# Graph attention layer: every message multiplied on ScalarE, spread rows for unused slots, a written-out mixing step and the clear on VectorE

### Which function is being tuned?

```python
xn = layernorm(x)                               # x: 6250 x 256, 206250 edges (src, dst)
h = (xn @ W).reshape(n, 4, 64)
h_l, h_r = (a_l * h).sum(-1), (a_r * h).sum(-1)
e = leaky_relu(h_l[row] + h_r[col], 0.2)        # row = src, col = dst
att = softmax of e over the edges of one row
gnn = segment_sum(att[:, :, None] * h[col], row)
x = x + gnn + linear_attention_mix(xn)
x = x + experts(layernorm(x))                   # 8 experts, the best 2 of each token
```

### What was edited?

Four edits. In the attention loop the messages of all four tiles of a group are multiplied on ScalarE, and VectorE's part of them is gone. The clear of `acc` moves from GpSimd, in the stage before the loop, to VectorE, behind the first row masks. The step that adds the mixing result to X, a hardware loop over 49 tiles with a wait behind each operation, is written out, with the product of the next tile issued ahead of the addition of this one. Unused slots get columns that differ by partition and position in place of one common column; this adds two operations on the keys and splits a third.

```diff
-                pool.memset(keys_b, LARGEST).then_inc(constants_made, 1)
+                pool.iota(keys[:].bitcast(I32), pattern=[[1, SW]], base=0, channel_multiplier=32).then_inc(constants_made, 1)
...
+                c.tick(dve.tensor_single_scalar(pad_cols, keys[:, 0:LW].bitcast(I32), (1 << COLBITS) - 1, ALU.bitwise_and))
+                c.link(dve.tensor_single_scalar(keys_b.bitcast(I32), keys[:].bitcast(I32), IDLE, ALU.bitwise_or))
...
-                c.tick(dve.tensor_single_scalar(base_i, base_i, (P << COLBITS) + PADCOL, ALU.bitwise_or))
+                c.tick(dve.tensor_single_scalar(base_i, base_i, P << COLBITS, ALU.bitwise_or))
...
-                c.link(dve.tensor_tensor(keys_b[:, EC:EC + LW].bitcast(I32), idle_i, base_i.to_broadcast([P, LW]), ALU.bitwise_or))
+                c.link(dve.tensor_tensor(idle_i, idle_i, base_i.to_broadcast([P, LW]), ALU.bitwise_or))
+                c.link(dve.tensor_tensor(keys_b[:, EC:EC + LW].bitcast(I32), idle_i, pad_cols, ALU.bitwise_or))
...
-            with dve.Fori(0, NT) as t:
-                c.turn(t, 2)
...
-                c.link(dve.scalar_tensor_tensor(y, y, n2[:, bass.ds(t, 1)], gout, ALU.mult, ALU.mult))
-                c.link(dve.tensor_tensor(xt, xt, y, ALU.add))
-            c.done(NT)
+            c.straight()
+
+            def scaled(t):
+                y = qkv[:, t, HID:HID + D]
+                return c.tick(dve.scalar_tensor_tensor(y, y, n2[:, t:t + 1], gout, ALU.mult, ALU.mult))
+
+            made = scaled(0)
+            for t in range(NT):
+                before, made = made, scaled(t + 1) if t + 1 < NT else None
+                c.need(before)
+                dve.tensor_tensor(X[:, t, :], X[:, t, :], qkv[:, t, HID:HID + D], ALU.add)
+            c.done(1)
...
-                pool.memset(acc[:], 0.0).then_inc(cleared, 1)
...
-                        for k in range(VT, GT):
+                        for k in range(GT):
                             t = g * GT + k
                             for h in range(HEADS):
                                 act.activation(heads[:, t, h, 0:HD], heads[:, t, h, 0:HD], ACT.Copy,
-                                               scale=heads[:, t, h, HD:HP]).then_inc(S["last_messages_made"], 1)
+                                               scale=heads[:, t, h, HD:HP]).then_inc(S["messages_made"], 1)
...
-                def messages(n, u, g):
-                    heads = heads_of(u)
-                    if g == 0:
-                        wait(dve, "exp_made", n + 1)
-                    t = g * GT
-                    dve.tensor_tensor(heads[:, t:t + VT, :, 0:HD], heads[:, t:t + VT, :, 0:HD],
-                                      heads[:, t:t + VT, :, HD:HP].broadcast_to([P, VT, HEADS, HD]), ALU.mult).then_inc(S["messages_made"], 1)
...
                 row_masks(0)
+                dve.memset(acc[:], 0.0).then_inc(S["acc_cleared"], 1)
...
-                        wait(pe, "messages_made", n * GP + g + 1)
-                        wait(pe, "last_messages_made", (n * GP + g + 1) * HEADS * (GT - VT))
+                        wait(pe, "messages_made", (n * GP + g + 1) * HEADS * GT)
```

More of the change, by code:

```diff
@@ L174, in binning_and_nodes @@
     ONE = 1 << 30
-    LARGEST = 131071.9921875 - (8191 - PADCOL) * 2.0 ** -7
+    IDLE = 0x47FFE000
     ABY = 24
@@ L200, in binning_and_nodes @@
         idle_i = carve(LW, I32)
+        pad_cols = carve(LW, I32)
         bits_i = carve(PBITS, I32)
@@ L206, in binning_and_nodes @@
         giota = carve(NG)
-        block_row, changes = carve(NG), giota
+        block_row, changes = partner.rearrange("p u c -> p (u c)")[:, 0:NG], giota
         start_col = carve(1)
@@ L789, in _ @@
             c.done(1)
-            with dve.Fori(0, NT) as t:
-                c.turn(t, 2)
-                y = qkv[:, bass.ds(t, 1), HID:HID + D].rearrange("p a c -> p (a c)")
-                xt = X[:, bass.ds(t, 1), :].rearrange("p a c -> p (a c)")
-                c.link(dve.scalar_tensor_tensor(y, y, n2[:, bass.ds(t, 1)], gout, ALU.mult, ALU.mult))
-                c.link(dve.tensor_tensor(xt, xt, y, ALU.add))
-            c.done(NT)
+            c.straight()
[8 more added lines that the diff above has]
+            c.done(1)
         @block.tensor
@@ L890, in attention @@
     BT = GP * GT
-    VT = GT // 2
     LANES = HEADS * GP
@@ L911, in attention @@
             ps_last = [pb(s2, f"ps_last{i}", [P, 512]) for i in range(GP)]
-            turned, last_turned, chain, cleared, ranks_made, breaks_made, kept = (sem(n) for n in (
-                "keys_turned", "last_turned", "slot_chain", "acc_cleared", "ranks_made", "breaks_made", "ranks_stored"))
+            turned, last_turned, chain, ranks_made, breaks_made, kept = (sem(n) for n in (
+                "keys_turned", "last_turned", "slot_chain", "ranks_made", "breaks_made", "ranks_stored"))
             block = s2.enter_context(nc.Block())
-            @block.gpsimd
-            def _(pool):
-                pool.memset(acc[:], 0.0).then_inc(cleared, 1)
             @block.sync
@@ L1001, in attention @@
                      ["ranks_in", "in_row_t_made", "left_copied", "hr_copied", "hr_turned", "so_far_made", "in_group_made", "left_spread", "top_turned", "slot_chain2",
-                      "below_made", "extras_made", "exp_made", "in_row_turned", "in_row_kept", "messages_made", "last_messages_made", "summed", "row_chain", "delta_made",
+                      "below_made", "extras_made", "exp_made", "acc_cleared", "in_row_turned", "in_row_kept", "messages_made", "summed", "row_chain", "delta_made",
                       "scale_made", "carried", "part_made", "acc_added", "ready", "finish_chain"])
@@ L1164, in add_sums @@
                     wait(dve, "acc_added", (m - 1) * HEADS)
+                    if not isinstance(m, int) or m == 0:
+                        wait(dve, "acc_cleared", 1)
                     dve.tensor_tensor(part[:, g % 2], ps_sum[:, g, 0:TW].rearrange("p (h c) -> p h c", h=HEADS),
@@ L1190, in step @@
                             add_sums(n - 1, g)
-                        messages(n, u, g)
                         if exists(n + 1):
```

### Where does the old version spend its time?

The page is one execution under the profiler, slowest core; times in us unless marked ns, Lnnn a source line. Parts: engine busy times, 40 slices in busy tenths (PEclk is TensorE's granted clock), DMA queues, the critical chain, the costliest instruction groups (busy, mean ns, idle before and its releaser), DMA issues. The chain is left out here.

```text
span 4517.1 us, 69549 instructions
## 1 busy us (share of the span) xinstructions
PE 2557.7 (57%) x15043; PEld 2018.8 (45%) x15043; DVE 3139.2 (69%) x8102; ACT 1939.8 (43%) x5940; POOL 2094.9 (46%) x2038
## 2 busy tenths in 40 slices
PE   0011166522666666666666666666663505999996
PEld 0011133311444444444444444444442504999996
DVE  7999977545666666666666666666665745888885
ACT  3000022231545455554545555455552114777774
POOL 0000000004777777777777777777772062222221
PEclk9965578565777877777777777777776557999998
DMA  2000000003454454444444444444455525777775
GB/s 71 0 0 0 12 24 28 6 0 108 131 129 129 133 129 133 128 130 131 127 133 128 132 129 128 134 128 132 127 123 52 200 88 163 212 212 214 210 209 166
DMA packets 257578, 516.07 MB, mean 114 GB/s; under 512 B 57276, under 2 KB 163590, under 8 KB 255568
## 3 DMA queue, kind: packets, MB, share of 16 engines
q0 software_dynamic: 107616, 268.44, 25.0%
q1 hardware_dynamic: 140784, 234.70, 16.1%
q10 hardware_dynamic: 8960, 11.04, 0.7%
HBM read 452.74 MB, written 66.75 MB: 115 GB/s over the span
## 5 line engine op out<-in xcount | busy, mean ns | idle before, releaser
L1050 POOL DMA_INDIRECT rows<-table,indices x1808 | 1801.1, 996 | 576.5 <-issue 546.4
L1251 PE MATMUL ps_sum<-rows,keys 128*128 128x265 f32 x3616 | 1118.6, 461 | 249.4 <-ACT rows L1078 243.8
L1251 PEld LDWEIGHTS ps_sum<-rows,keys 128*128 128x128 f32 x3616 | 779.6, 227 | 487.8 <-ACT rows L1078 212.8
L1078 ACT ACTIVATE rows<-rows 128x64 f32<-128x64 f32 x3616 | 908.2, 338 | 0.0
L918 POOL MEMSET acc<- 128x12740 f32 x1 | 10.7, 10715 | 1033.3 <-POOLq L477 1033.3
L1113 DVE TENSOR_TENSOR_SCAN ps_hr<-lane_breaks,ps_hr 16x512 f32<-16x512 f32 x113 | 137.5, 1217 | 503.0 <-PE ps_hr L1227 503.0
L1172 DVE SCALAR_TENSOR_TENSOR acc<-acc,scale,part 128x65 f32 x1808 | 400.9, 282 | 73.9 <-DVE part L1165 23.1
L1661 POOL DMA_INDIRECT sums<-acc,token_i x112 | 179.4, 1602 | 551.6 <-DVE acc L1736 524.9
L1239 PE MATMUL ps_turned<-identb,in_row_t 128*128 128x128 bf16 x1808 | 230.6, 268 | 286.3 <-DVE rows L1136 205.3
L1074 ACT ACTIVATE keys<-ps_turned 128x512 f32<-128x512 bf16 x452 | 265.7, 588 | 259.6 <-PE ps_turned L1239 259.4
L1165 DVE TENSOR_TENSOR part<-ps_sum,scale 128x260 f32<-128x260 f32 x452 | 193.7, 429 | 231.4 <-issue 229.8
(11 more groups left out here) (331 smaller groups left out, 4070.4 us busy)
## 6 DMA issues: line engine op xcount, KB each, us to landing
acc<-in_L_ffn_W_dram SPq DMA_DIRECT2D x112, 1024.0 KB, 5.6
ranks<-ranks_kept SPq DMA_DIRECT2D x113, 512.0 KB
rows<-table,indices POOLq DMA_INDIRECT x1808
in_slots<-zero SPq DMA_DIRECT2D x8, 1806.0 KB, 21.6
acc<-in_slots SPq DMA_DIRECT2D x56, 258.0 KB
table<-acc ACTq DMA_DIRECT2D x49, 130.0 KB, 1.9
sums<-X SPq DMA_DIRECT2D x7, 896.0 KB, 9.9
X<-in_x_dram SPq DMA_DIRECT2D x6, 1024.0 KB
```

The costliest lines, as they stand in the source:

```text
L1050: pool.indirect_dma_start(rows[:, u, t, 0:TW], None, table, bass.IndirectOffsetOnAxis(indices[:, u, t:t + 1], 0)).then_inc(S[f"gathered{u} ...
L1078: act.activation(heads[:, t, h, 0:HD], heads[:, t, h, 0:HD], ACT.Copy, scale=heads[:, t, h, HD:HP]).then_inc(S["last_messages_made"], 1)
L1251: ins = pe.matmul(ps_sum[:, g, 0:TW + HEADS + 1], in_row[:, g * GT + k, :], rows[:, u, g * GT + k, 0:TW + HEADS + 1], start=(k == 0), stop ...
```

### How long did it take before?

| | us |
|---|---|
| median of 3 runs (lowest to highest) | 4517.96 (4517.01 to 4525.3) |
| time of the profiled execution | 4519.01 |
| its span | 4517.1 |
| busy VectorE / TensorE / GpSimd / ScalarE | 3139.2 / 2557.7 / 2094.9 / 1939.8 |

### What was predicted before the run?

The prediction took the 113-step loop as the bound, with GpSimd's gathers and ScalarE's cycle nearly even. It summed 4518 + 745 (loop) - 46 (ahead of it) = 5217 us and predicted 5215 us, range 5120 to 5330.

### Faster or slower?

Slower: a run takes 14.4% more time than it did.

The changed kernel takes 5170.08 us in the median (5166.47 to 5171.89, 4 runs), the kernel before 4519.65 us beside it (4517.01 to 4525.3). The ratio is 1.1436, 95% interval 1.1416 to 1.1456: 650 us slower.

What follows compares the result with a forecast made beforehand.

Steps and rivals of the forecast that it cites:

- Two bounds nearly even before, GpSimd's issue of gathers and ScalarE's cycle: In the 113-step loop before the change: GpSimd's gather issue takes 20.8 us a step, ScalarE's cycle 21.2 us.
- The head of 9.5 us cannot overlap the messages: In each loop step: the next logit copy stands behind the messages in ScalarE's order, so 9.5 us adds to the groups.
- that it might shrink: In each loop step: if the 9.5 us head shrinks a little, a step becomes 27.7 us rather than 28.0.
- Four groups of 4.6 us: ScalarE in each loop step: a group becomes 0.60 + 4.02 = 4.6 us, the four 18.5 us.
- No time between the groups in which ScalarE waits for TensorE: In the four groups of each loop step: with eight more messages each, ScalarE has no wait for TensorE left.
- The step of 28.0, or 27.7 for the sum: Whole loop step: 9.5 + 18.5 = 28.0 us, or 27.7, against 21.1; +6.6 us, times 113, +745 us.
- VectorE's freed time lies outside the path: In the loop: one VectorE multiplication less per group does not shorten the head; no size was given.
- Ahead of the loop -46 us: Before the loop: mixing step -41 us, shift -10 us, new operations on the keys about 2 us; together -46 us.
- the written-out mixing step: Ahead of the loop: 49 tiles go from 1.79 us each to about 0.95, product and addition overlapping; -41 us.
- The clear of `acc` on VectorE: Around the loop's start: the clear falls into VectorE's wait for the first gathers, so it adds no time.
- the slowing of the gathers that was left open: At the first gathers: the clear on VectorE may slow their issue by some microseconds.
- A lower clock: In the loop: a thinner load may lower TensorE's granted clock and lengthen the head, pulling the time upward; no size given.

### Why was the prediction right, and which of its terms were off?

The main cause is that ScalarE takes the messages in its own program order, in a cycle that was already as long as a step of the attention loop. The cycle is a logit copy, a head (from the logit copy to the first mask copy, the copy of the matrix that says which slot belongs to which row) and four groups of one mask copy and their messages. It was predicted that doubling ScalarE's messages would lengthen a step by 6.6 us. With the messages moved alone, the kernel of before went from 4524.34 us, measured beside it, to 5228.63 us and its step from 21.03 to 27.28 us; the whole change has a step of 27.29 us and takes 5170.08 us, where 5215 were predicted, within 5120 to 5330.

The growth of 6.26 us a step can be added up from ScalarE's timelines over the 112 steps. The 32 more messages start 0.239 us apart, 7.6 us. They fill 1.7 us in which ScalarE had waited for TensorE between the groups, and 1.0 us in which it had waited for gathers. The head grows from 8.56 to 9.92 us in the mean, 1.4 us. Together 6.3 us.

Point by point:

- **Two bounds nearly even before, GpSimd's issue of gathers and ScalarE's cycle: right.** With a quarter of the gathers left out, so 5.2 us less of GpSimd's issue a step, the step of the kernel before fell by 0.36 us only, from 20.84 in its first 107 intervals to 20.48. In the changed kernel the same cut left the step at 27.27 us.
- **The head of 9.5 us cannot overlap the messages: right; that it might shrink: wrong.** ScalarE copies the next logits only behind the last message, and TensorE, the scans on VectorE and the exponential all follow from that copy. In one step read from each trace the head was 9.46 us before and 9.44 after. But in the mean it was 8.56 us before, since 43 of its 112 heads came behind a wait for gathers and took 7.6 us, and 9.92 after.
- **Four groups of 4.6 us: too large.** A group was put at the 0.60 us of a copy plus twice the 2.01 us of eight messages. But the shown duration of an instruction, or of a run of them, overlaps the next one by about 0.1 us, and the sum counted this three times in each group. Sixteen took 3.92 us and the group 4.30, and with one short wait the four took 17.43 us, 17.36 in the mean, not 18.5. The Trainium skill (ScalarE: Activation LUTs, section What ACT_TABLE_LOAD costs) states that successive activations overlap by about 93 ns; the trace has 99 ns, as messages last 338 ns and start 239 ns apart.
- **No time between the groups in which ScalarE waits for TensorE: right.** The waits ahead of the second to fourth mask copies fell from 1.74 to 0.01 us a step. The 63 us that remain in all, where 259 us stood before, belong to the first mask copy, at the end of the head.
- **The step of 28.0, or 27.7 for the sum: 27.29 measured.** So 113 x 6.26 = 707 us in place of 745, the larger part of the miss. Two errors partly cancel here: the groups were put 1.1 us too long and the head up to 0.7 us too short, so the step came out nearer than its terms.
- **VectorE's freed time lies outside the path: right.** With a product of the same size put back in its place on VectorE, the changed kernel took 5169.44 us against 5170.08.
- **Ahead of the loop -46 us: -60 measured.** The mis-sized term is the written-out mixing step. Its 49 tiles took 1.79 us each before and were put at 0.95 us, with the two operations nearly one behind the other; a tile took 0.73 us, since each starts 0.33 to 0.40 us behind the other, before that one's end. That gives 49 x 1.06 = 52 us in place of 41. The shift fell from 11.74 to 1.23 us, as predicted, once the clear no longer ran beside it on GpSimd, and the operations on the keys cost 1.9 us, where 2 had been put without a row for it.
- **The clear of `acc` on VectorE: right that it is free, and the slowing of the gathers that was left open did not come.** It ran for 10.68 us beside gathers that kept their 0.95 us, and ended 7 us ahead of the first logit copy.
- **A lower clock: right in direction.** The granted clock in the loop fell from 0.77 to 0.73 (of 2.4 GHz; it goes between the levels of 1.2 and 2.4) while TensorE's sums waited for messages, and the mean of its sums rose from 461 to 508 ns. It lengthens the head as the prediction feared: TensorE takes its last eight sums of a step ahead of the turn of the new logits, and in about one step of three it did so at half the clock, in 3.86 us in place of 2.06 in the steps read. In 37 of the 112 steps the head took over 10.5 us, 11.0 in the mean in place of 9.4; the granted clock just behind the logit copy was 0.51 there in the mean, and 0.99 in the other steps. With a quarter of the messages back on VectorE, so 12 a group on ScalarE, the clock was 0.79, no head was that long, and the head was 9.22 us in the mean: so the low clock is worth about 0.7 us of the step. Why it falls in one step of three and not in the others is open.

The prediction gave the spread rows (unused slots that read different rows of the table in place of one common row) no price. In the changed kernel they have none: without them and the two other edits it took 58.5 us more, and the loop's earlier start is 59.4 us. With half of the messages on VectorE, as before, the loop with spread rows was 17 us shorter than without. Its last steps hold groups of unused slots only, all with one row to read; there ScalarE waited 3.2, 7.7, 10.3 and 7.1 us for gathers before. A step of 27.3 us hides that delay, one of 21 us does not. Spread rows were not measured by themselves, so that the 17 us are theirs rests on the place in the loop. The three other edits together, with half of the messages on VectorE, took 4443.45 us, 81 us less than the 4524.34 us of the kernel before beside them.

### What carries over to other kernels?

Where an engine's order alternates between a chain of round trips that it has to wait out and a block of its own work, the step is the sum of the two, and its mean busy share (43% of the span here, 51% in the loop) says little of room: read the distance between two turns of the same instruction and split it. Moving work to such an engine costs its length less the waits inside its own block that it fills, here 7.6 us a step less 2.7 us of waits, and here 1.4 us more for a longer head came on top, even if the engine that gave it up is the busiest of all. Read the parts as means over all steps too: one step of each trace showed the same head, the means did not. And edits measured together should be measured apart: here 81 us of gain lay beneath 704 us of loss, and some 17 us of the gain showed only without the loss.

### What was not expected of the hardware?

- Gathers that all read one row of memory were slow here though they move the same bytes. In the last steps of the kernel before, the DMA engines were busy 0.88 to 0.96 of the time at 82 to 108 GB/s, against 0.48 at 131 GB/s just ahead of them; with the unused slots spread over rows it stayed at 0.42 to 0.44 at 127 to 133 GB/s.
- A clear of 128 x 12740 on GpSimd held up VectorE's shift of 128 x 2048 for its whole length (11.74 us, against 1.23 alone), while the same clear on VectorE (10.68 us) held up none of GpSimd's gathers. The Trainium skill (SBUF — State Buffer, section Who interferes with whom) states that an operation of VectorE that takes the port pair shared with GpSimd waits for the whole of a GpSimd instruction that was issued ahead of it, and that one with at most one input outside the modes with two ports does not contend. The wait of the shift, which started 0.05 us behind the clear, fits the first and the gathers beside VectorE's clear fit the second; no run here shows which ports either took.
- With 12 messages a group the granted clock in the loop (0.79) lay above that with 8 (0.77) and with 16 (0.73), so it did not follow the load in one direction. Why was not tested.
